# GpSimd, not VectorE, adds x to the second layer's result in a graph kernel's last stage

## The edit

The add of x goes from VectorE to GpSimd. GpSimd does it for group g-9 behind its gathers for group g, and for the last nine groups behind the last gathers. VectorE takes the statistics of a group one round later than before, three rounds behind the newest group, and normalizes it four rounds behind. `c2` has four buffers where it had two, and ScalarE's waits follow. SyncE's program is not changed.

```diff
--- before.py
+++ after.py
@@ -891,7 +891,7 @@
             x_cols = [sb(f"x_cols{n}", [D, U, P]) for n in range(2)]
             c1 = [sb(f"c1_{n}", [D + 1, U, P]) for n in range(2)]
             biased = [sb(f"biased{n}", [D, U, P]) for n in range(2)]
-            c2 = [sb(f"c2_{n}", [P, U, D]) for n in range(2)]
+            c2 = [sb(f"c2_{n}", [P, U, D]) for n in range(4)]
             y = [sb(f"y{n}", [P, U, D]) for n in range(4)]
             result = [sb(f"result{n}", [P, U, D]) for n in range(2)]
             stats = [sb(f"stats{n}", [P, U, 6]) for n in range(2)]
@@ -950,8 +950,20 @@
                             item[g.slot][0:g.parts, 2 * h:2 * h + 2, :].rearrange("p u d -> p (u d)"), None, both[:, :],
                             bass.IndirectOffsetOnAxis(ap=node_index[g.slot][0:g.parts, h:h + 1], axis=0),
                         ).then_inc(gathered[g.slot], 16)
+                    if g.back(SLOTS + 1):
+                        add_x(g.back(SLOTS + 1))
+
+                def add_x(g):
+
+                    pool.wait_ge(c2_ready, g.index + 1)
+                    if g.back(4):
+                        pool.wait_ge(result_ready, g.index - 3)
+                    nc.gpsimd.tensor_tensor(y[g.quad][0:g.parts, :, :], c2[g.quad][0:g.parts, :, :],
+                                            xs[g.slot][0:g.parts, :, :], ALU.add).then_inc(y_ready, 1)
 
                 each_group(body)
+                for j in range(GROUPS - SLOTS - 1, GROUPS):
+                    add_x(Group(j))
 
             @block.tensor
             def _(pe):
@@ -1017,17 +1029,9 @@
                 def lower(g):
 
                     dve.wait_ge(scaled_ready, g.index + 1)
-                    v.scalar_tensor_tensor(out=c2[g.pair][0:g.parts, :, :], in0=pre2[g.pair][0:g.parts, :, :],
-                                           scalar=1.0, in1=c2[g.pair][0:g.parts, :, :],
+                    v.scalar_tensor_tensor(out=c2[g.quad][0:g.parts, :, :], in0=pre2[g.pair][0:g.parts, :, :],
+                                           scalar=1.0, in1=c2[g.quad][0:g.parts, :, :],
                                            op0=ALU.mult, op1=ALU.max).then_inc(c2_ready, 1)
-
-                def add_x(g):
-
-                    dve.wait_ge(c2_ready, g.index + 1)
-                    if g.back(4):
-                        dve.wait_ge(result_ready, g.index - 3)
-                    v.tensor_tensor(y[g.quad][0:g.parts, :, :], c2[g.pair][0:g.parts, :, :],
-                                    xs[g.slot][0:g.parts, :, :], ALU.add).then_inc(y_ready, 1)
 
                 def take_stats(g):
                     dve.wait_ge(y_ready, g.index + 1)
@@ -1059,32 +1063,29 @@
                                                ALU.subtract, ALU.mult)
                     last.then_inc(result_ready, 1)
 
-                def step(new, middle, old):
-
-                    if middle:
-                        lower(middle)
-                        add_x(middle)
-                        take_stats(middle)
-                    if old:
-                        invert(old)
-                        normalize(old)
+                def step(new, third, fourth, fifth):
+
+                    if third:
+                        lower(third)
+                    if fourth:
+                        take_stats(fourth)
+                    if fifth:
+                        invert(fifth)
+                        normalize(fifth)
                     if new:
                         leak1(new)
-                    if middle:
-                        moments(middle)
+                    if fourth:
+                        moments(fourth)
 
                 def body(g):
-                    step(g, g.back(2), g.back(3))
+                    step(g, g.back(2), g.back(3), g.back(4))
 
                 v.memset(eps[:, :], EPS).then_inc(const_ready, 1)
                 for n in range(2):
                     v.memset(c1[n][D:D + 1, :, :], 1.0).then_inc(const_ready, 1)
                 each_group(body)
-                before_last, last = Group(GROUPS - 2), Group(GROUPS - 1)
-                step(None, before_last, Group(GROUPS - 3))
-                step(None, last, before_last)
-                invert(last)
-                normalize(last)
+                for j in range(GROUPS, GROUPS + 4):
+                    step(None, *(Group(j - n) if j - n < GROUPS else None for n in (2, 3, 4)))
 
             @block.scalar
             def _(act):
@@ -1113,9 +1114,9 @@
 
                 def scale(g):
                     act.wait_ge(pre2_ready, g.index + 1)
-                    if g.back(2):
-                        act.wait_ge(y_ready, g.index - 1)
-                    s.activation(c2[g.pair][0:g.parts, :, :], pre2[g.pair][0:g.parts, :, :], ACT.Copy,
+                    if g.back(4):
+                        act.wait_ge(y_ready, g.index - 3)
+                    s.activation(c2[g.quad][0:g.parts, :, :], pre2[g.pair][0:g.parts, :, :], ACT.Copy,
                                  scale=SLOPE).then_inc(scaled_ready, 1)
 
                 def root(g):
@@ -1128,8 +1129,8 @@
                 def body(g):
                     if g.back(2):
                         scale(g.back(2))
-                    if g.back(3):
-                        root(g.back(3))
+                    if g.back(4):
+                        root(g.back(4))
                     if g.on(1):
                         x_copy(g.on(1))
                     if g.on(2):
@@ -1142,10 +1143,10 @@
                 clear_empty(Group(1))
                 each_group(body)
                 scale(Group(GROUPS - 2))
-                root(Group(GROUPS - 3))
+                root(Group(GROUPS - 4))
                 scale(Group(GROUPS - 1))
-                root(Group(GROUPS - 2))
-                root(Group(GROUPS - 1))
+                for j in range(GROUPS - 3, GROUPS):
+                    root(Group(j))
 
 
 _INS = ["x", "src", "dst", "edge_attr_32", "L0_gnn_W1_msg", "L0_gnn_W1_edge", "L0_gnn_W1_root", "L0_gnn_b1",
```

## The computation

```python
def _egnn_conv(x, src, dst, edge_attr, W_msg, W_edge, W_root, b):
    msg = x[src] @ W_msg + edge_attr @ W_edge
    agg = jax.ops.segment_max(msg, dst, num_segments=x.shape[0])
    agg = jnp.where(jnp.isneginf(agg), 0.0, agg)
    return agg + x @ W_root + b
...
c1 = jax.nn.leaky_relu(_egnn_conv(X, src, dst, edge_attr, W1_msg, W1_edge, W1_root, b1))
c2 = jax.nn.leaky_relu(_egnn_conv(c1, src, dst, edge_attr, W2_msg, W2_edge, W2_root, b2))
...
x = _layernorm(x + c2)     # over the last axis, eps 1e-5
```

## Where the time went without the edit

| what | value |
|---|---|
| time, median of 3 runs | 1542.07 us (1539.49 to 1544.16) |
| the profiled execution: time, span | 1547.65 us, 1545.9 us |
| VectorE (DVE) busy over the span; in the last nine fortieths | 81%; nine tenths or more |
| GpSimd (POOL) busy over the span; in the last ten fortieths | 62%; about half, at the end nothing |
| TensorE's granted clock, mean over the span | 0.91 |

### One profiled run, no edit

One profiled execution on the slowest core, in us unless ns is written; L12 is line 12 of the kernel. 1 busy time (PEld: TensorE's weight loads), 2 busy tenths in 40 slices (PEclk: granted clock), 3 DMA queues, 4 the chain that ended last, 5 costly groups with the idle time before them and its releaser, 6 DMA issues. The chain is left out here.

```text
span 1545.9 us, 22364 instructions
## 1 busy us (share of the span) xinstructions
PE 1141.0 (74%) x6090; PEld 745.0 (48%) x6090; DVE 1244.6 (81%) x3559; ACT 579.0 (37%) x1375; POOL 955.1 (62%) x996
## 2 busy tenths in 40 slices
PE   3777777757666662777777776777739888888996
PEld 2444444435454442545555554555326655555564
DVE  4799989895666663688888888888709999999999
ACT  2222222221212210222222222222228777777885
POOL 6777777774555543677777776777445555455540
PEclk9899999987888885899999999999859999999998
DMA  8565655644555543677787776777637666667662
GB/s 161 154 168 152 169 152 154 164 137 123 140 143 139 139 124 93 173 234 221 225 232 215 230 236 190 225 230 215 192 108 213 198 203 199 201 202 209 201 199 76
DMA packets 256133, 275.80 MB, mean 178 GB/s; under 512 B 123588, under 2 KB 196556, under 8 KB 256009
## 3 DMA queue, kind: packets, MB, share of 16 engines
q1 hardware_dynamic: 174638, 113.75, 25.9%
q0 software_dynamic: 38176, 77.02, 22.5%
q10 hardware_dynamic: 43194, 83.59, 14.5%
HBM read 171.29 MB, written 102.82 MB: 177 GB/s over the span
## 5 line engine op out<-in xcount | busy, mean ns | idle before, releaser
L365 POOL DMA_INDIRECT item<-in_x,index x392 | 382.3, 975 | 186.7 <-issue 112.2
L706 POOL DMA_INDIRECT item_b<-near,index_b x392 | 372.8, 951 | 163.2 <-issue 110.2
L949 POOL DMA_INDIRECT item_n<-both,node_index x196 | 193.3, 986 | 185.2 <-DMA node_index<-pair_first 120.1
L191 PE MATMUL picked<-high,src_hot 128*128 128x196 bf16 x784 | 192.4, 297 | 136.0 <-DVE src_hot L180 136.0
L210 DVE TENSOR_TENSOR_SCAN messages<-bars,messages 96x512 f32<-96x512 bf16 x98 | 125.9, 1285 | 139.0 <-issue 118.3
L191 PE MATMUL picked<-low,src_hot 128*128 128x196 bf16 x784 | 191.3, 295 | 0.0
L210 DVE TENSOR_TENSOR_SCAN messages_b<-bars,messages_b 96x512 f32<-96x512 bf16 x98 | 125.6, 1281 | 63.0 <-PE messages_b L743 63.0
L191 PEld LDWEIGHTS picked<-high,src_hot 128*128 128x128 bf16 x784 | 98.1, 125 | 157.0 <-DVE src_hot L180 152.3
L588 ACT ACTIVATE rows<-rows_t 128x384 f32<-128x384 f32 x98 | 48.1, 491 | 333.8 <-PE rows_t L405 333.8
L867 ACT ACTIVATE rows_b<-rows_tb 128x384 f32<-128x384 f32 x98 | 48.1, 490 | 280.6 <-PE rows_tb L751 277.3
L413 PE MATMUL hist<-cols_hot,rows_hot 125*128 125x392 bf16 x400 | 107.2, 397 | 56.0 <-DVE cols_hot L489 56.0
(11 more groups left out here) (124 smaller groups left out, 2171.8 us busy)
## 6 DMA issues: line engine op xcount, KB each, us to landing
both<-rows_b ACTq DMA_DIRECT2D x97, 384.0 KB, 3.7
src_side<-feat ACTq DMA_DIRECT2D x97, 256.0 KB, 2.2
feat_b<-src_side SPq DMA_DIRECT2D x97, 256.0 KB, 4.1
near<-rows ACTq DMA_DIRECT2D x97, 192.0 KB
rows_b<-near SPq DMA_DIRECT2D x97, 192.0 KB
xs<-in_x SPq DMA_DIRECT2D x97, 192.0 KB, 3.3
out<-result SPq DMA_DIRECT2D x97, 192.0 KB
src_row<-src_rows SPq DMA_DIRECT2D x98, 128.0 KB, 3.6
```

The source lines that it names most:

```text
L191: last = nc.tensor.matmul(picked[:, u, 0:COLS2], src_hot[:, k, u:GROUP:U], part[:, k:GROUPS:ROWS2, :], start=(k == 0 and part is high), st ...
L365: p.indirect_dma_start(item[g.slot][0:g.parts, u, 0:D], None, x[:, :], bass.IndirectOffsetOnAxis(ap=index[g.slot][0:g.parts, u:u + 1], axi ...
L706: nc.gpsimd.indirect_dma_start(item[g.slot][0:g.parts, u, :], None, near[:, :], bass.IndirectOffsetOnAxis(ap=index[g.slot][0:g.parts, u:u ...
L949: nc.gpsimd.indirect_dma_start(item[g.slot][0:g.parts, 2 * h:2 * h + 2, :].rearrange("p u d -> p (u d)"), None, both[:, :], bass.IndirectO ...
```

## On the chip

The edit cost 24.1% of the run time.

The changed kernel takes 1915.58 us (median; 1913.73 to 1917.58) against 1543.12 us for the kernel before, measured on the same chip: a ratio of 1.2411, 95% interval 1.237 to 1.2451, or 372 us more. The profiled execution spans 1911.9 us. The two edge stages are as they were: GpSimd is busy for 761.9 us of the first 1140 before and 765.1 after. The whole difference lies in the node stage.

What follows compares the result with a forecast made beforehand. The prediction took a ring of waits through SyncE, VectorE and GpSimd to bound the node stage: terms summing to about 8.9 us a turn against 3.91, 89 x 5.0 = 445 us more, hence 1985 us, range 1880 to 2085.

Steps and rivals of the forecast that it cites:

- the ring that it named: Node stage: waits closing through SyncE, GpSimd and VectorE; one group a turn, about 8.9 us against 3.91; slower 0.93.
- That VectorE would stop being the limit: Node stage before: VectorE limits at 3.91 us a group; after the move the closed chain of waits binds from group 9.
- The terms of the turn: Node stage, one group's trip: result 2.11, index load issue 0.42, landing 3.2, gathers 2.3, add 0.9; about 8.9 us.
- statistics to the end of the result: VectorE, from the statistics of g-8 to the end of the result of g-9: 2.11 us.
- the way to the index load: SyncE, from the end of the result, through the store, until the index load is issued: 0.42 us.
- two gathers: GpSimd's two gathers for group g+2, with 0.3 us between them: about 2.3 us.
- the add on GpSimd: GpSimd's sum for g-7 behind the gathers of g+2: between 0.56 us and twice that, taken as 0.9.
- its landing: Landing of SyncE's index load for g+2: 1.9 to 5.4 us, taken as 3.2 because DMA queues would be emptier.
- The old median of 4.0 us: Median landing time of index loads read from the profile before the change, within 1.9 to 5.4 us.
- What would be left without the ring: Node stage, if sums ran ahead of index loads: VectorE's 55 us come off, ending near 1490 us; faster 0.05.
- TensorE as the cause: Follow-up rival, node stage: gathers wait for TensorE's layer-2 products to free their buffer; 1915 us unchanged; no chance given.

## Looking back

### Why the prediction was right, and where its reasons fell short

The prediction was 1985 us (1880 to 2085), slower; measured were 1915.58 us. The main cause of the outcome is the ring that it named: SyncE, which works in program order, loads the gather indices of group g+2 only after it has seen the sum of g-8 and stored the result of g-9, while GpSimd takes the sum of g-7 only behind the gathers of g+2. With the add nine groups behind the gathers one trip round this ring advances one group, and a trip took 8.12 us on average where a group had taken 3.91. Loading the indices three groups ahead instead of one, and nothing else, brought the kernel from 1915.58 to 1547.04 us, against 1543 before. Two groups ahead gave 1629.32 us, and the add eight groups behind gave 1621.59 us.

- **That VectorE would stop being the limit: right.** It fell from nine tenths busy in the stage to 40%, and its statistics waited 425.5 us for GpSimd's sums.
- **The terms of the turn.** The prediction summed 8.9 us; the stage's mean was 8.12, and a turn followed piece by piece had 8.33. In that one, statistics to the end of the result were put at 2.11 and took 1.90; the way to the index load at 0.42, and took 0.42; two gathers at 2.3, and took 2.24; the add on GpSimd at 0.9, and took 1.00. The term that was mis-sized is the index load. The prediction took 3.2 us for its landing and had no term for GpSimd's start after that. The load landed after 1.7 us (median), and the first gather began 0.81 us later: from issue to gather 2.44 to 2.83 us, 2.50 on average. Two errors cancelled in part, and that was luck: with the landing right and the start still left out, the same sum comes to 7.4 us a turn and about 1855 us, below the range. The old median of 4.0 us that the prediction began from was itself misread, as that view counted the gathers' landings too; the loads alone had 4.4. That the load would be quicker with emptier queues fits (97 GB/s in the stage, from about 200), but no run changed the queues alone. The index load's net 0.7 us and the result's 0.2 us, less 0.1 us by which the add was put too low, made the turn 0.78 us too long against the mean, and 89 x 0.78 = 69 us is what lies between forecast and result. As for the 0.2 us: in the row that the prediction read, a gather ran beside the four normalizations, which took 1.26 us; clear of one they took 1.05.
- **What would be left without the ring: wrong.** The prediction held that, were there no ring, VectorE's 0.56 us a group would come off and the kernel would end near 1490 us. With the indices three groups ahead it took 1547.04 us, for a second ring through the gather buffers and TensorE's layer 2 took over at 3.90 us a group. With sixteen gather buffers on top, or with the add seven groups behind, both rings were open, and it took 1563.32 and 1560.45 us, 1.2% more than before. There GpSimd's add fell into VectorE's normalization, a cost that the prediction had put at nothing: an instruction took 484 to 497 ns on average, against 339 before, and each of the 83 that took over 800 ns from 1200 to 1500 us ended 0.08 us after an add had ended. Four of them give back about 0.6 us a group, as much as the add had cost VectorE. Most of the 1.2% on top lies in VectorE's wait for ScalarE's scaled rows ahead of layer 1's maxima, 15.6 and 12.7 us in these kernels and 0.6 before; what lengthened it was not tried. So in the arrangements tried the add's move gains nothing even with the rings open.
- **TensorE as the cause: not in the changed kernel.** The profile named its layer-2 products as what ended 54 of GpSimd's 88 waits. With the index load issued ahead of the store, and nothing of TensorE's touched, it named them 4 times, and the kernel took 1787.82 us, 128 us less. In the changed kernel's own trace the products for which a gather must wait had ended at least 8.17 us before it began.

### What to carry to other kernels

When work moves to an engine that works in program order, write down for one group what each engine waits for and which group's work stands in front of it, and follow the waits until they close; the time of the trip, divided by the groups that it advances, is a lower bound that no busy share shows. How far behind is then a parameter like any other: here nine made it one group a trip, and one group less, or the indices one group earlier, made it two. The profile's name for what ended a wait is the last event that it saw, so compare the group numbers before believing it.

### What the runs showed of the hardware

GpSimd's add of two tiles held up VectorE's normalization (`tensor_scalar`, 128x96 in f32), which the prediction had not reckoned with. Where the add fell outside, an instruction took 325 ns on average (the changed kernel) and at most 330 from 1200 to 1500 us. In the same stretch of the two kernels in which the add fell inside (seven groups behind, or sixteen gather buffers), 83 of 578 took more than 800 ns, and each of these ended 0.08 us after an add had ended; the add itself took 1.01 us there and 1.00 in the changed kernel. The longest took 1839 ns, more than the add's 1.00 us beyond its usual time; it began while the gather ahead of the add still ran, and what held it before the add began is open. The Trainium skill, "SBUF — State Buffer", section "Who interferes with whom", has it that the two engines share a pair of ports, which `tensor_scalar` can take in its faster modes, and that the one that comes second waits for the whole of the other's instruction. The trace agrees that the wait lasts until the add has ended; but by its records 77 of the 83 normalizations began before the add, so it does not bear out that the one that came second waited. That it is the ports was not tried by itself.

The add took 1002 ns on GpSimd and 560 ns on VectorE. The Trainium skill, "GPSIMD Engine Reference", section "4.1 Engine selection", puts an operation with two inputs at about twice as slow there; this trace has 1.8 times.

An index load of 1 KB landed after 1.7 us (median) in the emptied stage and after 4.4 us in the kernel before, and where the trace tells the landing, the first gather in the emptied stage began 0.81 us behind it. From issue to gather that is 2.50 us on average; with the add eight behind, one trip had 3.80. In this ring all of it was paid. TensorE's granted clock in the stage fell from 1.00 to about 0.7 while TensorE waited more (about 67% busy where it had been 90%); the same eight layer-2 products show as 1.13 us or 2.02 us, at the upper and the lower of its two levels (2.4 and 1.2 GHz). None of that lay on the ring that set the time.
